# A relational graph layer: the second aggregation as a dense three-pass product, with link counts made in the main loop

**Profile.** How to read it: one execution, slowest core, us unless ns; L and a number is a source line. 1 busy time by engine, 2 the same in 40 slices (tenths; PEclk the granted TensorE clock), 3 DMA queues, 4 the chain that set the end, 5 groups by cost and what they waited for, 6 DMA issues and landing times.

```text
span 1659.5 us, 33650 instructions
## 1 busy us (share of the span) xinstructions
PE 1529.6 (92%) x8866; PEld 1349.7 (81%) x8867; DVE 1087.6 (66%) x2338; ACT 527.9 (32%) x635; POOL 933.1 (56%) x738
## 2 busy tenths in 40 slices
PE   0899879999999999999999999999999939799998
PEld 0577669999999999999999989999999939655554
DVE  9899846666666666666665565565565532388887
ACT  7578323433343333333333432333332302000000
POOL 0110346666666566666666676776676550377764
PEclk9999989999999999999999999999999969899999
DMA  8611368888878887888788888888888751489997
GB/s 224 167 40 35 92 195 202 206 219 229 206 202 229 223 204 200 234 217 208 201 237 212 209 210 248 207 205 249 225 207 244 164 121 55 159 304 306 320 310 260
DMA packets 103485, 339.64 MB, mean 205 GB/s; under 512 B 19576, under 2 KB 21487, under 8 KB 103450
## 3 DMA queue, kind: packets, MB, share of 16 engines
q0 software_dynamic: 63136, 229.68, 54.8%
q1 hardware_dynamic: 37495, 105.55, 19.1%
q10 hardware_dynamic: 2819, 4.01, 0.9%
HBM read 269.38 MB, written 73.63 MB: 207 GB/s over the span
## 4 chain that ended last, share of the span: by engine, by line
PE 62%; DMA 17%; DVE 9%; issue 5%; POOL 4%; ACT 1%; DVEq 1%; ACTq 0%; SPq 0%; POOLq 0%
PE psY L1162 13%; PE psY L1164 12%; PE psY L1163 12%; DMA node_sums<-y_out,sum_row 11%; PE psT L1266 8%; PE psY L1329 7%; PE psT L1329 3%; DMA w_raw<-xw_rows,idx_xw 2%; PE psY L1208 2%; PE psT L1252 2%; DVE oh_c L929 1%; POOL invbuf L468 1%; DVE oh_hi L921 1%; DMA h_gathered_too<-h_rows,idx_src 1%; POOL h_gathered L460 1%
## 5 line engine op out<-in xcount | busy, mean ns | idle before, releaser
L1162 PE MATMUL psY<-w_ring,a_hi 128*128 (+1 forms) x1752 | 611.6, 349 | 0.0
L1164 PE MATMUL psY<-w_ring,a_lo 128*128 (+1 forms) x1752 | 589.2, 336 | 0.0
L1163 PE MATMUL psY<-w_ring,a_hi 128*128 (+1 forms) x1752 | 588.7, 336 | 0.0
L473 POOL DMA_INDIRECT node_sums<-y_out,sum_row x136 | 230.0, 1691 | 237.8 <-DVE sum_row L1042 168.4
L1162 PEld LDWEIGHTS psY<-w_ring,a_hi 128*128 128x128 f32 (+1 forms) x1752 | 332.3, 190 | 0.0
L1163 PEld LDWEIGHTS psY<-w_ring,a_hi 128*128 128x128 f32 (+1 forms) x1752 | 330.8, 189 | 0.0
L1164 PEld LDWEIGHTS psY<-w_ring,a_lo 128*128 128x128 f32 (+1 forms) x1752 | 329.5, 188 | 0.0
L678 ACT ACTIVATE y_out<-psY,invbuf 128x768 f32<-128x768 f32 x136 | 122.5, 901 | 625.9 <-PE psY L1164 406.9
L1058 DVE TENSOR_TENSOR a_lo<-psT,a_hi 128x768 fp32r<-128x768 f32 x137 | 130.9, 955 | 215.6 <-ACT a_hi L662 213.8
L520 POOL DMA_INDIRECT w_raw<-xw_rows,idx_xw x162 | 153.2, 946 | 138.7 <-DMA xw_rows<-acc 76.8
L1266 PE MATMUL psT<-same_dst,h_gathered 128*128 128x128 f32 x1644 | 213.8, 280 | 15.3 <-DVE same_dst L1028 8.8
(11 more groups left out here) (228 smaller groups left out, 1400.4 us busy)
## 6 DMA issues: line engine op xcount, KB each, us to landing
w_raw<-in_L_gnn_W_rel_dram SPq DMA_DIRECT2D x34, 2304.0 KB
node_sums<-in_L_gnn_b_rgcn_dram SPq DMA_DIRECT2D x1, 3750.0 KB
x_nodes<-in_x_dram SPq DMA_DIRECT2D x5, 672.0 KB
h_rows<-h_gathered ACTq DMA_DIRECT2D x10, 336.0 KB
xw_rows<-acc SPq DMA_DIRECT2D x10, 336.0 KB
out_dram<-acc SPq DMA_DIRECT2D x10, 336.0 KB
acc<-node_sums SPq DMA_DIRECT2D x4, 672.0 KB
w_raw<-xw_rows,idx_xw POOLq DMA_INDIRECT x162, 4.5
```

The lines of the kernel that those rows point to most:

```text
L473: nc.gpsimd.indirect_dma_start(sum_dram, bass.IndirectOffsetOnAxis(sum_row[u][:, 0:1], 0), ysb[u][:, :], None, compute_op=ALU.add).then_in ...
L1162: mm(o, hi, w_hi(c, h), start=(c == 0), stop=False)
L1163: mm(o, hi, w_lo(c, h), start=False, stop=False)
L1164: last = mm(o, lo, w_hi(c, h), start=False, stop=(c == KC - 1))
```

**Old kernel.**

| what | value |
|---|---|
| median of 3 runs | 1663.16 us (1661.05 to 1663.8) |
| the profiled execution's own time, its span | 1661.28 us, 1659.5 us |
| busy share of the span: PE, PEld, DVE, ACT, POOL | 92%, 81%, 66%, 32%, 56% |
| mean granted PE clock | 0.979 of full |
| chain that ended last, by engine | PE 62%, DMA 17%, DVE 9%, issue 5%, POOL 4% |
| L473, scatter-add of messages, POOL | 136 times, 1691 ns each |
| L1329, selector products, PE (one matmul of 384 columns counts twice) | 648 in the rows, 487 to 493 ns |
| L520, gathers of `xw_rows`, POOL | 162 times, 946 ns each |
| L1252, column moves in the loop, PE, 168 columns | 239 ns each |
| DMA from 0 to 50 us | 231 GB/s |

**Computes.**

```python
h = jnp.maximum(_layernorm(x, axis=-1), 0.0)
ones = jnp.ones((src.shape[0],), dtype=x.dtype)
seg = edge_type * n + dst
agg = jax.ops.segment_sum(h[src], seg, num_segments=N_REL * n)
cnt = jax.ops.segment_sum(ones, seg, num_segments=N_REL * n)
mean = agg.reshape(N_REL, n, -1) / jnp.maximum(cnt, 1.0).reshape(N_REL, n, 1)
h1 = jnp.einsum('rni,rio->no', mean, W_rel) + h @ W_root + b_rgcn
xw = h1 @ W_gcn
deg = jax.ops.segment_sum(ones, dst, num_segments=n) + 1.0
dinv = jax.lax.rsqrt(deg)
norm = dinv[src] * dinv[dst]
out = jax.ops.segment_sum(xw[src] * norm[:, None], dst, num_segments=n)
out = out + xw * (dinv * dinv)[:, None]
return x + out + b_gcn
```

**Change tried.** The selector stage, its gathers, the `xw_rows` store and the control words for it are gone. In their place the kernel counts the links of each pair of nodes. Edges are sorted into 30 groups (3 thirds of `dst` x 10 blocks of `src`) rather than 10; 256 edges of one group are a grain, and there are up to 108 grains. A grain makes two pairs of one-hots on DVE (source within its block, 128 wide; destination within its third, 418 wide), two fp16 products add it to one running total in PSUM on PE, and ACT copies the total as int16 into the snapshot of its group; the difference of two snapshots is one group's counts. The column moves are done at double rate in the loop's tiles 0 to 39. Grains 0 to 79 go into tiles 40 to 79, two in each; grains 80 to 89 go behind the loop, and 90 to 107 into the GCN product, two in each of nine blocks. The counts (split in high and low parts, as `xw` is) are then multiplied with `xw` held on chip: 10 blocks x 10 source blocks x 2 halves x 3 passes. `x` shares its memory with the snapshots and is loaded a second time behind the read-back of the sums; `b_gcn` is added to it by ten accumulating DMAs instead of POOL additions.

```diff
-    G = R + NB
+    DP = 3
+    HN = -(-N // DP)
+    HW = HN + HN % 2
+    NQ = DP * NB
+    G = R + NQ
+    GRAIN = 2 * P
+    GRAINS = (E + NQ * GRAIN) // GRAIN
-    AGG_TILES = -(-((E + NB * (P - 1)) // P) // U) * U
-    TW = 194
+    AGG_TILES = 2 * GRAINS
+    TW = 218
...
+    SORT_PAIRS = SURE_PAIRS // 2
+    IN_LOOP = 4 * (SURE_PAIRS - SORT_PAIRS)
+    PER_BLOCK = 2
+    GAP = GRAINS - PER_BLOCK * (NB - 1)
...
             pair(0)
-            with eng.Fori(1, SURE_PAIRS) as j:
+            with eng.Fori(1, SORT_PAIRS) as j:
+                pair(j)
+            if sorted_:
+                sorted_()
+            pair(SORT_PAIRS)
+            with eng.Fori(SORT_PAIRS + 1, SURE_PAIRS) as j:
                 pair(j)
...
         def _(sp):
...
-            for b in range(NB):
-                sp.wait_ge(s_xw, b + 1)
-                for lo, hi in PARTS:
-                    sp.dma_start(xw_dram[b * ND + lo:b * ND + hi, :], acc[lo:hi, slot_of(b), :]).then_inc(s_xwst, 16)
+            for lo, hi in PARTS:
+                sp.dma_start(x_kept[lo:hi, :, :], nodes(x)[lo:hi, :, :]).then_inc(s_xkept, 16)
...
         def _(pool):
...
+            def add_bias(b):
+                nc.gpsimd.indirect_dma_start(
+                    x_kept[:, b, :], None, b_gcn.rearrange("(o d) -> o d", o=1),
+                    bass.IndirectOffsetOnAxis(zero_row[:, 0:1], 0), compute_op=ALU.add).then_inc(s_xb, 16)
...
-            pool.wait_ge(s_bias, 32)
+            pool.wait_ge(s_xkept, 32)
             for b in range(NB):
-                nc.gpsimd.tensor_tensor(xt[:, b, :], xt[:, b, :], bgcn, ALU.add).then_inc(s_xb, 1)
-
-            def gather_rows(w, u):
...
+                add_bias(b)
...
         def _(act):
...
+            def snapshot(j):
+                group = group_of(act, j)
+                act.wait_ge(s_counted, j + 1)
+                nc.scalar.copy(snaps[:, bass.ds(group + 1, 1), :].rearrange("p o n -> p (o n)"),
+                               psT[1][0:ND, 0:HW]).then_inc(s_snap, 1)
...
             def pair(j):
                 for u in range(2):
                     if not (first_pair(j) and u == 0):
                         act.wait_ge(s_prod, 2 * j + u)
                     tile_hi(2 * j + (u + 1), 1 - u)
+                    grain = 4 * j + (2 * u - 4 * SORT_PAIRS)
+                    if counting[0]:
+                        snapshot(grain)
                     split_next_hi(2 * j + u, first_pair(j) and u == 0)
+                    if counting[0]:
+                        snapshot(grain + 1)
                     tile_out(2 * j + u, u, j)
...
+            for j in range(IN_LOOP, GAP):
+                snapshot(j)
+            gcn_hi(0)
+            for b in range(NB):
+                todo = grains_of(b)
+                for j in todo[:len(todo) // 2]:
+                    snapshot(j)
                 if b:
                     gcn_out(b - 1)
+                if b + 1 < NB:
+                    gcn_hi(b + 1)
+                for j in todo[len(todo) // 2:]:
+                    snapshot(j)
...
         def _(dve):
...
+            def link_group():
+
+                step(V.tensor_scalar(pos_i[:, 1, :], src_f[:, :], float(RECIPROCAL), None, ALU.mult))
...
+                V.tensor_scalar(edge_v[:, 0, :], hi_f[:, :], 1.0, None, ALU.add)
+                step(V.tensor_scalar(edge_v[:, 1, :], pos_f[:, 0, :], 1.0, None, ALU.add))
...
+            def grain(j, u):
+                if not (isinstance(j, int) and j < 2):
+                    dve.wait_ge(s_counted, j - 1)
+                for i in range(2):
+                    V.tensor_scalar(hot_src[u][:, i, :], iota_h[:, 0:P], src_at[:, bass.ds(2 * j + i, 1)], None,
+                                    ALU.is_equal)
+                    last = V.tensor_scalar(hot_dst[u][:, i, :], iota_d[:, :], dst_at[:, bass.ds(2 * j + i, 1)], None,
+                                           ALU.is_equal)
+                last.then_inc(s_grain, 1)
...
                     if columns[0]:
-                        if not first_pair(j):
-                            dve.wait_ge(s_tab2, 2 * j + (u - 1))
-                        dst_onehots(2 * j + u, 4 * j + 2 * u, u)
+                        for i in range(2):
+                            n = 4 * j + (2 * u + i)
+                            if not (first_pair(j) and u == 0):
+                                dve.wait_ge(s_tab2, n - 1)
+                            dst_onehots(n, 8 * j + (4 * u + 2 * i), i)
                     same_dst(2 * j + (u + 2), u, psT[1][:, BANK:BANK + P])
                     diagonal(2 * j + (u + 3), 1 - u)
                     sum_rows(2 * j + u, u, j)
+                    if counting[0]:
+                        for i in range(2):
+                            grain(4 * j + (2 * u + i + 2 - 4 * SORT_PAIRS), i)
                     split_next_lo(2 * j + u)
...
+            for j in range(IN_LOOP + 2, GAP):
+                grain(j, j % 2)
+            gcn_lo(0)
             for b in range(NB):
...
+                todo = grains_of(b)
+                for j in todo[:len(todo) // 2]:
+                    grain(j, j % 2)
+                if b == 1:
+                    dve.wait_ge(s_xb, 16 * NB)
+                if b:
+                    sums_start(b - 1)
+                if b + 1 < NB:
+                    gcn_lo(b + 1)
+                for j in todo[len(todo) // 2:]:
+                    grain(j, j % 2)
+            dve.wait_ge(s_snap0, 1)
+            dve.wait_ge(s_snap, GRAINS)
+            node_links(0)
+            node_links(1)
+            dve.wait_ge(s_self, NB - 1)
+            for b in range(NB - 1):
+                xw_rest(b)
             sums_start(NB - 1)
             dve.wait_ge(s_self, NB)
...
+            xw_rest(NB - 1)
+            for b in range(NB):
+                result(b)
+                if b + 2 < NB:
+                    node_links(b + 2)
...
         def _(pe):
...
-            def tile_product(t, u):
+            def tile_product(t, u, first_grain):
...
+                        last = mm(o, alo[u][:, c, :], part[0][:, c, cols], start=False, stop=(c == KC - 1))
+                        if counting[0] and h == 0 and c == 1:
+                            grain(first_grain, 0)
+                    if h == 0:
+                        broadcast_dst(t + 2, u, psT[1][:, BANK:BANK + P])
+                last.then_inc(s_prod, 1)
+                if counting[0]:
+                    grain(first_grain + 1, 1)
+
+            def grain(j, u):
+                pe.wait_ge(s_grain, j + 1)
+                first = isinstance(j, int) and j == 0
+                if not first:
+                    pe.wait_ge(s_snap, j)
+                for i in range(2):
+                    last = mm(psT[1][0:ND, 0:HW], hot_src[u][:, i, 0:ND], hot_dst[u][:, i, :], start=first and i == 0,
+                              stop=False, skip_group_check=True)
+                last.then_inc(s_counted, 1)
...
+            for b in range(NB):
+                pe.wait_ge(s_llo, b + 1)
+                if b >= 2:
+                    pe.wait_ge(s_fin, b - 1)
+                else:
+                    pe.wait_ge(s_xw, NB - 1 + b)
+                for k in range(NB):
+                    if b == 0:
+                        pe.wait_ge(s_xlo, k + 1)
+                    for h in range(2):
+                        o = psY[b % 2][0:ND, h * BANK:h * BANK + HALF]
+                        cols = slice(h * HALF, (h + 1) * HALF)
+                        mm(o, links_hi[b % 2][:, k, :], xw_hi[:, k, cols], start=k == 0, stop=False, skip_group_check=True)
+                        mm(o, links_hi[b % 2][:, k, :], xw_lo[:, slot_of(k), cols], start=False, stop=False,
+                           skip_group_check=True)
+                        last = mm(o, links_lo[b % 2][:, k, :], xw_hi[:, k, cols], start=False, stop=k == NB - 1,
+                                  skip_group_check=True)
+                last.then_inc(s_linked, 1)
```

More of the change, by code:

```diff
@@ L55, in relational_gnn_kernel @@
     BANK = 512
-    G = R + NB
+    DP = 3
+    HN = -(-N // DP)
+    HW = HN + HN % 2
+    PART_RECIPROCAL = (1 << 20) // HN + 1
+    assert N * PART_RECIPROCAL < 1 << 24 and all(n * PART_RECIPROCAL >> 20 == n // HN for n in range(N))
+    NQ = DP * NB
+    G = R + NQ
+    GRAIN = 2 * P
+    GRAINS = (E + NQ * GRAIN) // GRAIN
+    assert HW <= BANK and NQ <= R
     MSG_TILES = (E + R * P) // P
-    U = 6
-    AGG_TILES = -(-((E + NB * (P - 1)) // P) // U) * U
-    TW = 194
+    AGG_TILES = 2 * GRAINS
+    TW = 218
     assert MSG_TILES % 2 == 0 and max(MSG_TILES, AGG_TILES) < TW
-    assert MSG_TILES * P + ET < 1 << 15
+    assert max(MSG_TILES, AGG_TILES) * P + ET < 1 << 15
     LAYERS = R + 1
@@ L126, in relational_gnn_kernel @@
         wraw = nc.alloc_sbuf_tensor_at("w_raw", [P, KC, D], f32, offset=ring_at + 16 * WN)
-        rows6 = wraw
-        xt = sb("x_nodes", [ND, NB, D], f32)
+        ring_end = ring_at + 16 * WN
```

(196 more changed lines are left out.)

194 lines of the change are left out of this document (84 added, 110 removed).

**After the run.** The kernel now needs 1.7% more time.

The changed kernel takes 1690.09 us (median of 4 runs, 1688.22 to 1695.62) against 1663.43 us before: ratio 1.0169, 95% interval 1.0143 to 1.0195. It is slower by 27 us where about 36 us faster was forecast. The span of its profiled execution is 1686.4 us, before 1659.5 us.

A forecast was written before the change was run, and what follows sets the result against it. The tensor engine (PE) was taken to bound the main loop, busy 149.04 of 150 us. Terms -120 - 9 + 12 + 36 + 10 + 35 = -36 gave about 1628 us, range 1590 to 1668.

The forecast's parts named there:

- What the dense product saves: Second aggregation and the store and gathers before it: 217 us removed, 600 matmuls in 100 us instead; together -120 us.
- The stall in the GCN product: GCN product: DVE waits for the reload of x and ten bias additions before splitting block 2; PE stall of 35 us.
- Between the loop and the GCN product: Ahead of the GCN product: the 10.1 us one-row DVE step beside POOL's bias additions goes, -9 us.
- The loop: Main loop: 40 tiles with doubled column moves, 40 with four counting products, each about 0.45 us more PE; +36 us.
- The strongest way to slower: Loop: counting's handshake among DVE, PE and ACT stalls PE 0.6 us more in 80 tiles; +48, giving 1676 us.
- raise it to some 85% there, still under PE: Loop: DVE's one-hots bring DVE to some 85% busy, still below PE.
- Preparation: Before the loop: 64 groups instead of 44 lengthen the scan and its kin, partly covered by DVE's idle time; +12 us.
- The counting in the GCN product: GCN stretch: the 18 counts and their copies cost about 10 us.

**Why the prediction was wrong.**

The main cause of the slower time is a wait: in the GCN product PE stands for 49.5 us, because DVE, in order, waits in block 1 for x plus bias before it goes on to the split and the one-hots that PE needs, and the bias only lands then. With that wait moved to the last two blocks, and nothing else changed, the kernel took 1647.49 us, against 1663.96 us for the kernel before and 1690.09 us with the wait early. The prediction named this stall, but sized it at 35 us, and other terms were too small or missing. The stall alone does not explain the miss: without its 35 us the forecast would have been -71 us, and with the wait moved the kernel gained 16.5.

- **What the dense product saves: right, slightly too large.** Forecast -120 us for the aggregation with what leads up to it, measured -111.3 and -3.0. The 600 matmuls came at 0.178 us each, not 0.167 (122 in 20 us, from which that was taken, are 0.164).
- **The stall in the GCN product: right mechanism, mis-sized.** Forecast 35 us, measured 53 (137.6 us from the first to the last GCN product, 84.6 with the late wait). The 35 does not follow from its own terms: 17 us of reload, 17 of POOL and 6 of landing, less two blocks of 7, are 26. The reload of x was put at 17 us, by its 3.84 MB alone and the DMA rate of the first 50 us. It lies in the queue behind the last 2.30 MB of the sums, which the first GCN transposition releases; from that transposition to the landing of x 31.6 us went by, 6.14 MB at 194 GB/s. The ten bias additions were put at 23 us, from the scatter-add's 1.7 us of POOL and 6 us of landing. They took 2.0 us of POOL and 0.3 us between, and the last landed 15.2 us after its start: 36 us. Of these 67.6 us PE went on for the first 21, and from the landing to its next matmul another 2.7 went by: 49.3, near the traced wait of 49.5.
- **Between the loop and the GCN product: the wrong sign.** Forecast -9 us, measured +8.5. The step failed by leaving out the ten grains that the change puts there. The gain was real: from the first transposition to the first product went 4.6 us instead of 11.4, since the 10.08 us DVE step is gone. But PE reaches the grains only after 18.2 us in which it waits for nothing that the profile shows; it is likely the pass over the 27 pairs of tiles that the loop provides for (95) and this input does not have (it runs 68). In the kernel before the chain shows DVE in the same stretch going through 26 rounds 0.69 us apart; for PE this is argued from the code and not shown. Then each grain is a round trip of 1.72 us through PE, ACT and PE, with PE's granted clock at 0.50, against 1.00 in the loop. With nine of the ten moved into the GCN product, the first transposition came 15 us earlier, and the GCN product took 12.9 us longer.
- **The loop: forecast +36 us, measured +56.** For tiles 40 to 79, with the counting, 0.45 us a tile was forecast and 0.52 measured; of these 20.7 us 6.5 are again idle time of PE (8.9 us, before 2.4), most of it waiting for DVE to compare destinations. The strongest way to slower, a handshake of the counting that costs 0.6 us more in each of 80 tiles, did not come about there; a loss of that size came in the 40 tiles without counting, by another way. For tiles 0 to 39 the sum took PE's added column products alone. With the second set of one-hots left out on DVE and PE's products kept, a tile took 8.95 us, against 8.62 before and 9.59 with both sets: 0.33 us are PE's, 0.64 are DVE's. The step that failed is that DVE's one-hots "raise it to some 85% there, still under PE", so that DVE costs nothing. DVE was busy 104.96 of 150 us there, 70%, and held PE all the same: every few tiles a 5.03 us weight split stands in its queue ahead of the one-hots, and PE waits after it. A mean share does not show that.
- **Preparation: about right.** Forecast +12 us, measured +8.8.
- **The counting in the GCN product: a little small.** Forecast 10 us; with the long wait gone, the product took 84.6 us against 69.8 before, 14.8 more.

The forecasts add up to -36 us and the measured stages to +27. Of the 63 us between, about 20 lie in the loop, 18 in the long wait, 17.5 between loop and GCN product, 5 in the counting beside that product and 5.5 in the dense product's own side; preparation gave 3 back.

A part that holds: in the kernel before, a DVE multiplication of 125 x 10 numbers took 10.08 us while POOL did its bias additions (18.13 us from 1337.36), and ended with them at 1355.5; one of the same shape earlier in that kernel takes 0.171 us.

```profile
1337.36 18.13 POOL L517 TENSOR_TENSOR x_nodes<-x_nodes,h_gathered 125x768 f32<-125x768 f32 x10
...
1345.44 10.08 DVE L1099 TENSOR_TENSOR degree<-degree_kept,dinv 125x10 f32<-125x10 f32 x1 [19.52 <-issue]
```

The Trainium skill's page "SBUF — State Buffer", section "Who interferes with whom", says that a DVE instruction with two SBUF inputs contends with a GpSimd instruction that reads SBUF, and that the port pair they share is an exclusive lock. The trace agrees in kind, and shows the wait over several additions on end (2.34 us each in the rows), not one; the two were not tried apart. In the changed kernel both are gone, the additions, which became DMAs, and the multiplication itself: 6.8 us fewer ahead of the GCN product, and the landing of ten DMAs on the path behind it.

**What to carry to other kernels.**

When work moves off an engine's path into DMAs, ask for the first instruction that waits for the last of them, and what stands behind it in that engine's order: here nothing needed x plus bias before the dense product, and one wait in block 1 instead of the last two cost 42.6 us, more than the 16.5 us that the rest of the change gained. Size a reload from the event that releases it, with all that is queued ahead of it. And judge an engine that helps the bottleneck by its longest run of work between two deliveries, not by its busy share.

**What was not expected of the hardware.**

- Ten accumulating DMAs of one 3 KB row to 125 partitions landed slowly: 2.3 us apart in issue, the last 15.2 us after its start, while DMA moved 107 GB/s (1458 to 1494 us); plain loads of x and the sums just before went at 194 GB/s.
- After the loop, PE is idle for 18.2 us in all kernels with the counting, with nothing to wait for that the profile shows (19.1 before, where the profile names the read-back of the sums): the pass over tiles that are not there does not seem to be free, and in these kernels work placed behind it started after that idle time and at the lower of the two clocks (granted 0.50, that is 1.2 GHz). A pair of counting products spans 0.93 us there, and 0.52 to 0.57 us in the GCN product at full clock.
